# A selective-scan kernel: who adds the step size, and where the product delta * u lives

### What does this kernel compute?

```python
delta = softplus(dt + dt_proj_b)                 # step size, 384 channels x pixels
deltaA = exp(delta[..., None] * A)               # decay, for each of 16 states
deltaBu = (delta * u)[..., None] * Bp[:, :, None, :]   # drive, for each of 16 states
def step(h, abc):
    a_t, b_t, c_t = abc
    h = a_t * h + b_t
    return (h, einsum('bds,bs->bd', h, c_t))
```

### What does the change do?

GpSimd does the add of the step size in step 12, behind its own `prod` and ahead of drive 15. VectorE still multiplies by u in step 13, into one of two alternating halves of a new buffer `held`. The halves also hold what `pre` and `soft` held (the convolution's result and the logarithm) until du replaces it. VectorE no longer waits for drive 15 before it writes du, and GpSimd's `prod` in steps 12 and 13 no longer waits for the add or for du. Drive 0 of the next chunk, in step 13, still waits for du.

```diff
-        pre, u = sb("pre", [P, ND, TC]), sb("u", [P, ND, TC])
-        soft = pre
+        held, u = sb("held", [P, 2, ND, TC]), sb("u", [P, ND, TC])
         delta = sb("delta", [P, 2, ND, TC])
-        du = sb("du", [P, ND, TC])
...
+        def next_of(n):
+
+            return (n.off + 1) % 2
...
@@ GpSimd @@
-            def after_vector(n, s):
-
-
-                if on("A", n) and s == 12:
-                    pool.wait_ge(delta_set.sem, delta_set.after(n, "x"))
-                if on("A", n) and s == 13:
-                    pool.wait_ge(du_set.sem, du_set.after(n, "x"))
+            def step_sizes(n, nxt):
+
+                pool.wait_ge(ln_set.sem, ln_set.after(n, "x"))
+                nc.gpsimd.tensor_tensor(delta[:, nxt], delta[:, nxt], held[:, nxt], ALU.add).then_inc(delta_set.sem, 1)
...
                 for s in range(ST):
-                    if S:
-                        after_vector(n, s)
                     if O and s == 0:
                         scale_third(n.shift(-1), ST - 1)
                     if S and s >= 1:
                         scale_third(n, s - 1)
+                    if on("U", n) and s == 12:
+                        step_sizes(n, 1 - par)
...
                         if sB >= ST:
                             pool.wait_ge(du_set.sem, du_set.after(n, "x"))
-                        nc.gpsimd.tensor_tensor(drive[:, t % RING, :, 1:], du[:], brow[:, t % RING, :].unsqueeze(1).broadcast_to([P, ND, TC]),
+                        nc.gpsimd.tensor_tensor(drive[:, t % RING, :, 1:], held[:, state // ST % 2], brow[:, t % RING, :].unsqueeze(1).broadcast_to([P, ND, TC]),
                                                 ALU.mult).then_inc(driven.sem, 2 if state == 1 else 1)
@@ VectorE @@
-                    if A and s == 12 and n.off >= 0:
-                        dve.wait_ge(ln_set.sem, ln_set.after(n, "x"))
-                        nc.vector.tensor_tensor(delta[:, nxt], delta[:, nxt], soft[:], ALU.add).then_inc(delta_set.sem, 1)
                     if A and s == 13 and n.off >= 0:
                         dve.wait_ge(delta_set.sem, delta_set.after(n, "x"))
-                        if S:
-                            dve.wait_ge(driven.sem, driven.after(n, f"{ST - 1}"))
-                        nc.vector.tensor_tensor(du[:], delta[:, nxt], u[:], ALU.mult).then_inc(du_set.sem, 1)
+                        nc.vector.tensor_tensor(held[:, nxt], delta[:, nxt], u[:], ALU.mult).then_inc(du_set.sem, 1)
```

More of the change, by code:

```diff
@@ L648, in take_conv @@
                 o = filled_by(n if m else n.shift(-1), f"conv{m}")
-                if m == 0 and n.off >= 0:
-                    act.wait_ge(*((delta_set.sem, delta_set.after(n.shift(-1), "x")) if n.off else (delta_first, ND)))
+                if m == 0 and n.later():
+                    act.wait_ge(driven.sem, driven.after(n.shift(-1), f"{ST - 1}"))
                 inner = o[:, 0:ROWS * WIDE].rearrange("p (r w) -> p r w", w=WIDE)[:, :, 0:SIDE]
-                nc.scalar.activation(pre[:, m, :].rearrange("p (r w) -> p r w", w=SIDE), inner, ACT.Identity, bias=vecs[:, 0, m:m + 1]).then_inc(pre_set.sem, 1)
+                nc.scalar.activation(held[:, next_of(n), m, :].rearrange("p (r w) -> p r w", w=SIDE), inner, ACT.Identity, bias=vecs[:, 0, m:m + 1]).then_inc(pre_set.sem, 1)
             def take_z(n, m):
@@ L663, in take_dt @@
                 o = filled_by(n, f"dt{m}")
-                nc.scalar.activation(soft[:, m, :], o[:, 0:TC], ACT.Abs, bias=vecs[:, 1, m:m + 1]).then_inc(abs_set.sem, 1)
+                nc.scalar.activation(held[:, nxt, m, :], o[:, 0:TC], ACT.Abs, bias=vecs[:, 1, m:m + 1]).then_inc(abs_set.sem, 1)
                 if n.off < 0:
@@ L687, in silu_of_first @@
                 act.wait_ge(*((third_set, 9) if m == 2 else (pre_set.sem, pre_set.after(n, f"{m}"))))
-                nc.scalar.activation(u[:, m, :], pre[:, m, :], ACT.Silu).then_inc(u_first, 1)
+                nc.scalar.activation(u[:, m, :], held[:, next_of(n), m, :], ACT.Silu).then_inc(u_first, 1)
             def silus(n):
@@ L693, in silus @@
                     act.wait_ge(du_set.sem, du_set.after(n.shift(-1), "x"))
-                    nc.scalar.activation(u[:], pre[:], ACT.Silu).then_inc(u_set.sem, 1)
+                    nc.scalar.activation(u[:], held[:, next_of(n)], ACT.Silu).then_inc(u_set.sem, 1)
                 if on("O", n):
@@ L704, in softplus_exp @@
                 act.wait_ge(abs_set.sem, abs_set.after(n, f"{ND - 1}"))
-                nc.scalar.activation(soft[:], soft[:], ACT.Exp, scale=-1.0).then_inc(exp_set.sem, 1)
+                soft = held[:, next_of(n)]
+                nc.scalar.activation(soft, soft, ACT.Exp, scale=-1.0).then_inc(exp_set.sem, 1)
             def softplus_log(n):
                 act.wait_ge(exp_set.sem, exp_set.after(n, "x"))
+                soft = held[:, next_of(n)]
                 if n.off < 0:
@@ L712, in softplus_log @@
                     return
-                nc.scalar.activation(soft[:], soft[:], ACT.Ln, bias=1.0).then_inc(ln_set.sem, 1)
+                nc.scalar.activation(soft, soft, ACT.Ln, bias=1.0).then_inc(ln_set.sem, 1)
             def decay_step(n, c, s, m, par):
@@ L987, in third_of_first @@
                 x = bank(n, f"xin{m}")[:, 0:TH].rearrange("p (r w) -> p r w", w=SIDE)
-                y = pre[:, m, :].rearrange("p (r w) -> p r w", w=SIDE)
+                y = held[:, next_of(At(-1)), m, :].rearrange("p (r w) -> p r w", w=SIDE)
                 for i, tap in enumerate((1, 4, 7, 0, 3, 6, 2, 5, 8)):
@@ L1048, in step_size @@
                     dve.wait_ge(ln_first, m + 1)
-                    return nc.vector.tensor_tensor(delta[:, nxt, m], delta[:, nxt, m], soft[:, m], ALU.add).then_inc(delta_first, 1)
+                    return nc.vector.tensor_tensor(delta[:, nxt, m], delta[:, nxt, m], held[:, nxt, m], ALU.add).then_inc(delta_first, 1)
                 def times_u(m):
                     dve.wait_ge(delta_first, m + 1)
-                    return nc.vector.tensor_tensor(du[:, m], delta[:, nxt, m], u[:, m], ALU.mult)
+                    return nc.vector.tensor_tensor(held[:, nxt, m], delta[:, nxt, m], u[:, m], ALU.mult)
                 dve.wait_ge(dt_set.sem, dt_set.after(n, f"{ND - 1}"))
@@ L1061, in first_inputs @@
                 dve.wait_ge(b_loaded[0], 16)
-                nc.vector.tensor_tensor(drive[:, 0, :, 1:], du[:], brow[:, 0, :].unsqueeze(1).broadcast_to([P, ND, TC]),
+                nc.vector.tensor_tensor(drive[:, 0, :, 1:], held[:, nxt], brow[:, 0, :].unsqueeze(1).broadcast_to([P, ND, TC]),
                                         ALU.mult).then_inc(drive_first, 1)
```

### What does the profiler show before the change?

The page is one execution under the profiler, slowest core; times in us unless marked ns, Lnnn a source line. Parts: engine busy times, 40 slices in busy tenths (PEclk is TensorE's granted clock), DMA queues, the critical chain, the costliest instruction groups (busy, mean ns, idle before and its releaser), DMA issues. The chain is left out here.

```text
span 694.0 us, 10921 instructions; the slowest of 8 cores (692.9 to 694.0 us)
## 1 busy us (share of the span) xinstructions
PE 619.1 (89%) x3861; PEld 507.3 (73%) x3861; DVE 520.2 (75%) x842; ACT 396.5 (57%) x801; POOL 408.8 (59%) x286
## 2 busy tenths in 40 slices
PE   9998689679977987897688778898999999999997
PEld 6665466448655755675467666798999999999997
DVE  6698999999999999999999995796444334333344
ACT  2767766876787678767866764654224134123143
POOL 3199999879987989798999984595000000000000
PEclk9999899999999999999979999999999999999999
DMA  8347645455645556455656630400000000000000
GB/s 177 63 121 117 109 97 115 89 93 91 118 87 86 97 112 92 83 107 99 165 141 145 121 59 1 102 2 1 1 14 10 6 14 2 14 14 1 14 10 18
DMA packets 38694, 48.68 MB, mean 70 GB/s; under 512 B 7152, under 2 KB 37872, under 8 KB 38384
## 3 DMA queue, kind: packets, MB, share of 16 engines
q1 hardware_dynamic: 35520, 44.36, 34.0%
q10 hardware_dynamic: 3120, 3.62, 1.6%
HBM read 45.90 MB, written 2.06 MB: 69 GB/s over the span
## 5 line engine op out<-in xcount | busy, mean ns | idle before, releaser
L935 POOL TENSOR_TENSOR drive<-du,brow 128x1152 f32<-128x1152 f32 x95 | 251.9, 2653 | 9.5 <-DMA brow<-rows_dram 9.5
L1042 DVE TENSOR_TENSOR_SCAN hst<-far,drive 128x385 f32<-128x385 f32 x192 | 175.4, 947 | 5.1 <-ACT far L728 4.9
L728 ACT ACTIVATE far<-delta,aneg 128x384 f32<-128x384 f32 x192 | 111.4, 587 | 58.8 <-DVE hst L1042 56.6
L509 PE MATMUL gather<-ident,prod 128*128 128x128 f32 x864 | 115.6, 281 | 9.2 <-ACT gather L728 8.8
L1355 POOL TENSOR_SCALAR trs<-tmv 96x3 f32<-96x3 f32 x16 | 8.9, 559 | 189.9 <-DVE tmv L1724 189.3
L509 PEld LDWEIGHTS gather<-ident,prod 128*128 128x128 f32 x864 | 103.5, 146 | 20.4 <-issue 14.7
L910 POOL TENSOR_TENSOR prod<-hst,crow 128x384 f32<-128x384 f32 x96 | 89.9, 936 | 34.4 <-DVE hst L1042 17.2
L1026 DVE TENSOR_TENSOR prod<-hst,cps 128x768 f32<-128x768 f32 x96 | 89.5, 933 | 3.1 <-DVE hst L1042 3.1
L1039 DVE TENSOR_TENSOR_SCAN hst<-gather,carry,drive 128x384 f32<-128x384 f32 x80 | 80.0, 1000 | 4.7 <-PE gather L509 4.3
L504 PE MATMUL cps<-low,pick_r 128*128 128x384 f32 x96 | 49.3, 514 | 34.9 <-DVE prod L1026 34.8
L728 ACT ACTIVATE gather<-delta,aneg 128x384 f32<-128x384 f32 x96 | 56.4, 587 | 25.8 <-DVE hst L1039 25.8
(11 more groups left out here) (248 smaller groups left out, 1320.5 us busy)
## 6 DMA issues: line engine op xcount, KB each, us to landing
brow<-rows_dram SPq DMA_DIRECT2D x96, 192.0 KB, 4.1
crow<-crows_dram SPq DMA_DIRECT2D x96, 192.0 KB, 4.4
out_dram<-x_a SPq DMA_DIRECT2D x8, 144.0 KB, 1.8
weights<-wmm_dram ACTq DMA_DIRECT2D x1, 1024.0 KB, 8.1
weights<-wkt_dram ACTq DMA_DIRECT2D x1, 1024.0 KB, 9.5
x_a<-x_dram SPq DMA_DIRECT2D x1, 936.0 KB, 9.1
out_dram<-x_b SPq DMA_DIRECT2D x8, 72.0 KB, 2.0
weights<-wmt_dram ACTq DMA_DIRECT2D x1, 512.0 KB, 8.1
```

Source lines behind the costliest of these rows:

```text
L509: return nc.tensor.matmul(gather_flat[:, bass.ts(b, P)], src[:, b % ND, bass.ts(b // ND, P)], ident[:], is_transpose=True, start=(s == 0 a ...
L728: nc.scalar.activation(decay[m], delta[:, par, m, :], ACT.Exp, scale=aneg[:, m, s:s + 1]).then_inc(decayed.sem, 1)
L935: nc.gpsimd.tensor_tensor(drive[:, t % RING, :, 1:], du[:], brow[:, t % RING, :].unsqueeze(1).broadcast_to([P, ND, TC]), ALU.mult).then_in ...
L1042: nc.vector.tensor_tensor_scan(hst[:, s % RING, m, :], far[:, m // 2, 0:1 + TC], drive[:, s % RING, m, :], 0.0, ALU.mult, ALU.add).then_in ...
```

### How fast was the old version?

| | before |
|---|---|
| time, median of 3 runs | 696.13 us (695.76 to 697.42) |
| the profiled execution, its own time | 695.8 us |
| its span on the slowest core | 694.0 us |
| busy: TensorE / VectorE / ScalarE / GpSimd | 619.1 / 520.2 / 396.5 / 408.8 us |
| granted clock of TensorE, mean of a core | 0.982 to 0.985 |
| last drive product of GpSimd begins (end of the scan stage) | 408.2 us |

### What was predicted before the run?

It took VectorE to bound the scan stage (61.5 of 65 us a chunk). The 2.4 us saved a chunk are given back, with 3 us lost in all: 699.0 us, range 691 to 704 us.

### What happened to the run time?

New time over old: 1.0188, so slower.

The changed kernel takes 709.69 us (709.36 us the fastest), against 696.77 us for the kernel before in the same comparison. The ratio is 1.0188, 95% interval 1.0172 to 1.0204: slower by 13 us. One of the four runs of the changed kernel, of 721.16 us, was in a slower state, in which one die shows a lower clock, and the ratio leaves such runs out.

What follows compares the result with a forecast made beforehand.

Steps and rivals of the forecast that it cites:

- What the change takes from VectorE: Step 12 and before du: idle 0.74, add 1.36, idle 0.30 us go; 2.4 us a chunk, 12 in all.
- the two engines shut each other out: VectorE's add that began during a GpSimd drive product took 3.53 us, ending about 1.2 us after that product.
- du comes behind drive 15: Chunk at 212 us: drive 15 starts first; du ends near 219.1 us against 218.9 before, near 220 behind prod 12.
- What that costs at the place itself: At du, 2.4 us given back plus 0 to 2 us lost a chunk, 0 to 10 in all; 3 taken.
- So the 2.4 us are given back: Du's later end, behind the add and drive 15, cancels VectorE's 2.4 us saving in each chunk; 3 us loss taken.
- GpSimd's load has room for it: GpSimd, busy 58.8 of 65 us a chunk, gains about 2.63 us and loses waits of 1.97 and 1.57 us.
- The prediction's other side: Du not shut out for a whole product; VectorE keeps 2 us of each 2.4: 686 us; over 0.3% faster: 0.24.

### Why was the prediction wrong?

The main cause of the 13 us: with the add ahead of it on GpSimd, the drive product of state 15 (drive 15) is made just when VectorE wants to make du. Du takes 3.7 to 4.5 us instead of 1.36, TensorE, which needs the VectorE product behind du, stands idle for 3.7 us or more in one piece, and its clock falls. On the slowest core du's place cost 4.2 us and the two steps behind it, at the lower clock, 7.7 us. One added wait, which lets GpSimd make drive 15 only after du, brought the kernel from 709.7 to 696.3 us.

- **What the change takes from VectorE: right in kind, a little less in size.** The prediction had 2.4 us a chunk. With that wait in place the stretch of two steps that holds du took 8.8 us in the middle chunks instead of 10.7, so 1.9 us were there to be had.
- **That the two engines shut each other out, and that du comes behind drive 15: right.** It was read from one row of the trace before, an add of 3.53 us that began during a drive product. All five du were held up; in two of the five GpSimd's next short product slipped in ahead as well (4.47 us), which the prediction had as a possibility.
- **What that costs at the place itself: right in size.** The prediction had 0 to 10 us in all and took 3; measured it was 4.2 us on the slowest core and 3.2 to 4.6 us on the others.
- **The step that failed: "So the 2.4 us are given back: 0 to 2 us lost a chunk, 0 to 10 us in all; I take 3 us."** The sum stopped where du ends and put the rest at nothing: it asked of no other engine what it does meanwhile. TensorE needs VectorE's product of state 12, which stands behind du. Two pauses of TensorE, 1.3 and 1.8 us, became one of 3.7 us (7.6 us in the first chunk), and in most chunks its clock fell to 1.2 GHz just as the convolution of the next chunk was due (0.53 us for a matmul instead of 0.34). The sums over the states that come behind (`gather`) were late, and VectorE waited for them in the two steps after du: 7.7 us over four chunks on the slowest core, 5.6 to 8.3 us on the others. A dip of the clock in an earlier step, which was there before, got deeper on three of the eight cores, for 2.4 us on the slowest. With matmuls of no use put into the pause, and du as long as ever, the clock stayed at 1.00 behind it, the two steps took 6.1 us in the three middle chunks, as before the change, instead of the 7.7 to 8.9 us where the clock had fallen, and the median span of the cores fell from 706.5 to 700.3 us (the time only from 709.7 to 706.8 us, as two cores had dips elsewhere).
- **"GpSimd's load has room for it": right for the sum of its busy time, wrong for the order.** With the wait that protects du, a later product of GpSimd (the gate of the output) came late to TensorE, and 1.0 of the 1.9 us won in a chunk was lost again. In the last of the five chunks 1.5 us were won and 3.7 to 4.0 us lost on seven of eight cores, where TensorE's clock stayed low behind its pause (0.50 to 0.60 over 5 us); on the eighth, with a clock of 1.00 there, the same two steps took 6.7 us instead of 8.9 to 9.2. The kernel then took 696.3 us against 696.7 us, no clear difference. The prediction's other side, 686 us if du got through, was out of reach for these two reasons.
- **Which half of the change it was.** With the add moved and the old buffer and waits kept, the kernel took 709.0 us: VectorE then waits 3.0 us for drive 15 instead of being shut out by it. With only the buffers and waits changed, and the add left on VectorE, it took 704.1 us: on the slowest core the add was held up in two of five chunks and took 5.95 and 4.70 us.
- **Left open:** why one core's clock falls in a given chunk and another's does not, with the same pause. It decides which core is the slowest, and so part of the measured time. Whether the change or chance made the earlier dip deeper is open too.

### What carries over to other kernels?

Where VectorE and GpSimd both work from SBUF, a wait that keeps one idle during an operation of the other may cost nothing: look for what would start in its place before it is taken away, and for what is queued right behind an operation that moves. And when a long operation or wait is put on the engine that feeds TensorE, the sum has to go on to TensorE: how long its pause gets, what it runs right behind it, and who waits for that.

### What did the runs show of the hardware?

- An operation of VectorE that is shut out does not always come next. After drive 15 the short product of GpSimd went first in two of five chunks on the slowest core (du 4.47 us instead of 3.68), and with only the buffers and waits changed one add of 1.36 us was held up by three GpSimd operations in a row and took 5.95 us.
- The hold is booked as busy time. Du shows as 3.68 us busy; with a wait for drive 15 in front of it the same delay showed as 3.01 us idle and 1.36 us busy, at the same total time (709.7 and 709.0 us). VectorE's busy time rose by 5.3 us though five adds were taken from it.
- VectorE's scans and its product with C, which read PSUM, ran beside GpSimd's drive products at their normal 0.95 and 0.93 us.
- The same pause of 3.7 us brought the clock down on one core (0.66 in the 5 us behind it) and not on another (1.00) in the same execution and chunk. Two pauses of 1.29 and 1.79 us in the kernel before left the clock at 1.00, on the core where one pause of 3.68 us did not.
